# Graph attention with a mixture of experts: initial loads in another order, the output bias product one stage later, the edge mask in parts

## The edit

The weights and biases of q, k and v get a semaphore of their own and are loaded right after the first four graphs of x; the adjacency of those four graphs follows, then x of graphs 4 to 11. Wo, the gate's weights and the two broadcast biases come after these. The product bv @ Wo moves from step -3 to step -1, into another bank, and its addition to bo from step -2 to step 0. GpSimd adds the output bias to graph t in step t, not to graph t+3. The mask is made in six parts: graphs 0 to 3 in step -1, 4 to 11 in step 1, and the other 52 in four parts of 13 in steps 7 to 10, where it was 0 to 11 in step -1 and 52 at once in step 10.

```diff
-    X_START, X_FIRST = 4, 12
+    X_START, X_FIRST, MARKS = 4, 12, 4
...
-            for dst, src in ((wq_sb, wq), (wk_sb, wk), (wv_sb, wv), (wo_sb, wo), (gw_sb, gate_w)):
+            for dst, src in ((wq_sb, wq), (wk_sb, wk), (wv_sb, wv)):
+                sp.dma_start(dst[:, :], src).then_inc(s["proj_loaded"], 16)
+            for j, src in ((0, bq), (1, bk), (2, bv)):
+                sp.dma_start(bqkv[:, j:j + 1], src.rearrange("(p a) -> p a", a=1)).then_inc(s["proj_loaded"], 16)
+            sp.dma_start(aa[:, 0:X_START, :], adj_v[:, 0:X_START, :]).then_inc(s["adj_start_loaded"], 16)
+            sp.dma_start(xa[:, X_START:X_FIRST, :], x_v[:, X_START:X_FIRST, :]).then_inc(s["x_first_loaded"], 16)
+            for dst, src in ((wo_sb, wo), (gw_sb, gate_w)):
                 sp.dma_start(dst[:, :], src).then_inc(s["small_loaded"], 16)
-            for j, src in ((0, bq), (1, bk), (2, bv)):
-                sp.dma_start(bqkv[:, j:j + 1], src.rearrange("(p a) -> p a", a=1)).then_inc(s["small_loaded"], 16)
             for dst, src in ((bo_bc, bo), (gb_bc, gate_b)):
                 sp.dma_start(dst[:, :], src.rearrange("(a d) -> a d", a=1).to_broadcast([P, dst.shape[1]])
                              ).then_inc(s["small_loaded"], 16)
-            sp.dma_start(xa[:, X_START:X_FIRST, :], x_v[:, X_START:X_FIRST, :]).then_inc(s["x_first_loaded"], 16)
-            sp.dma_start(aa[:, 0:X_FIRST, :], adj_v[:, 0:X_FIRST, :]).then_inc(s["adj_first_loaded"], 16)
+            sp.dma_start(aa[:, X_START:X_FIRST, :], adj_v[:, X_START:X_FIRST, :]).then_inc(s["adj_first_loaded"], 16)
...
-                g = t + XT
+                g = t
                 if live(g):
                     if static(t) and g == 0:
                         pool.wait_ge(s["bias_done"], 1)
...
                 if static(t) and t == -XT:
-                    dve.wait_ge(s["small_loaded"], 16 * 10)
                     dve.wait_ge(s["parity_done"], 1)
                     v.tensor_scalar(pair_of[:, :], pair_of[:, :], QSCALE, None, ALU.mult)
+                    dve.wait_ge(s["proj_loaded"], 16 * 6)
                     v.tensor_copy(bv_cols[:, :], bqkv[:, 2:3].to_broadcast([P, P])).then_inc(s["const_dve"], 1)
-                if static(t) and t == -QKV:
+                if static(t) and t == 0:
+                    dve.wait_ge(s["small_loaded"], 16 * 4)
                     dve.wait_ge(s["bias_psum"], 1)
-                    v.tensor_tensor(bo_bc[:, :], bank[0][:, 0:D], bo_bc[:, :], ALU.add).then_inc(s["bias_done"], 1)
-                if static(t) and t == X_FIRST - 2:
-                    dve.wait_ge(s["adj_rest_loaded"], 16)
-                    mark_absent(X_FIRST, G)
+                    v.tensor_tensor(bo_bc[:, :], out_bank[:, 0:D], bo_bc[:, :], ALU.add).then_inc(s["bias_done"], 1)
+                if static(t) and t == 1:
+                    dve.wait_ge(s["adj_first_loaded"], 16)
+                    mark_absent(X_START, X_FIRST)
+                if static(t) and 0 <= X_FIRST - 2 - t < MARKS:
+                    part = t - (X_FIRST - 1 - MARKS)
+                    if part == 0:
+                        dve.wait_ge(s["adj_rest_loaded"], 16)
+                    mark_absent(X_FIRST + part * (G - X_FIRST) // MARKS, X_FIRST + (part + 1) * (G - X_FIRST) // MARKS)
...
                 if static(t) and t == -1:
-                    dve.wait_ge(s["adj_first_loaded"], 16)
-                    mark_absent(0, X_FIRST)
+                    dve.wait_ge(s["adj_start_loaded"], 16)
+                    mark_absent(0, X_START)
...
                 if live(t):
                     if static(t):
-                        pe.wait_ge(s["mask_done"], 1 if t < X_FIRST else 2)
-                        pe.wait_ge(s["bias_done"], 1)
+                        pe.wait_ge(s["mask_done"], 1 if t < X_START else 2 if t < X_FIRST else 2 + MARKS)
                     absent_edges(0)
...
-                if static(t) and t == -XT:
+                if static(t) and t == -1:
                     pe.wait_ge(s["const_dve"], 1)
-                    mm(bank[0][:, 0:D], bv_cols[:, :], wo_sb[:, :], start=True, stop=True).then_inc(s["bias_psum"], 1)
+                    pe.wait_ge(s["small_loaded"], 16 * 4)
+                    mm(out_bank[:, 0:D], bv_cols[:, :], wo_sb[:, :], start=True, stop=True).then_inc(s["bias_psum"], 1)
                 g = t + QKV
                 if live(g):
                     b = (k + QKV) % 2
+                    if static(t) and g == 0:
+                        pe.wait_ge(s["proj_loaded"], 16 * 6)
...
                 if live(t - 1):
+                    if static(t) and t == 1:
+                        pe.wait_ge(s["bias_done"], 1)
                     wait(pe, s["x2_done"], t - 1)
```

More of the change, by code:

```diff
@@ L190, in graph_attention_moe @@
         s = {n: sem(n) for n in (
-            "small_loaded", "x_start_loaded", "x_first_loaded", "x_rest_loaded",
+            "proj_loaded", "small_loaded", "adj_start_loaded", "x_start_loaded", "x_first_loaded", "x_rest_loaded",
             "adj_first_loaded", "adj_rest_loaded", "experts_loaded",
@@ L460, in step @@
                         wait_apart(pool, s["experts_loaded"], 16 * 4)
-                        wait_apart(pool, s["mask_done"], 2)
+                        wait_apart(pool, s["mask_done"], 2 + MARKS)
                     g_.tensor_copy(w12_hi[:, piece], w12_sb[:, piece]).then_inc(s["w12_hi_done"], 1)
```

## The computation

```python
h = layernorm(x)
q, k, v = heads(h @ Wq + bq), heads(h @ Wk + bk), heads(h @ Wv + bv)
scores = where(adj > 0, q @ k.T / sqrt(16), -9e15)
x = x + (softmax(scores) @ v) @ Wo + bo
h = layernorm(x)
probs = softmax(h @ gate_w + gate_b)              # top 2 of 16, renormalised
x = x + sum_e dispatch[e] * ((silu(h @ w1[e]) * (h @ w2[e])) @ w3[e])
```

## Baseline

| | before |
|---|---|
| time, median of 3 runs | 648.94 us (648.52 to 651.19) |
| profiled execution, its own time | 648.24 us |
| its span in the trace | 646.5 us |
| TensorE matmul busy | 571.5 us (88%) |
| VectorE busy | 499.0 us (77%) |
| ScalarE busy | 448.6 us (69%) |
| GpSimd busy | 409.9 us (63%) |
| TensorE on the chain that ended last | 76% |

### Its profile

One profiled execution on the slowest core, in us unless ns is written; L12 is line 12 of the kernel. 1 busy time (PEld: TensorE's weight loads), 2 busy tenths in 40 slices (PEclk: granted clock), 3 DMA queues, 4 the chain that ended last, 5 costly groups with the idle time before them and its releaser, 6 DMA issues.

```text
span 646.5 us, 21041 instructions
## 1 busy us (share of the span) xinstructions
PE 571.5 (88%) x4692; PEld 490.7 (76%) x4693; DVE 499.0 (77%) x1854; ACT 448.6 (69%) x1922; POOL 409.9 (63%) x587
## 2 busy tenths in 40 slices
PE   3999899999999999999999779999989999999400
PEld 2788788887887887888888658889878898898300
DVE  3799999998998998999999767666656666666284
ACT  1799799998998998988998835556555565565200
POOL 4222878877687777777876676777656566657400
PEclk9999999999999999999999989999999999999755
DMA  6995000100010000000001312233433332222299
GB/s 160 291 328 161 25 25 24 33 28 26 19 33 23 21 25 27 25 26 25 25 25 49 71 42 72 83 102 108 111 100 91 91 87 78 79 70 70 78 387 321
DMA packets 55817, 56.02 MB, mean 87 GB/s; under 512 B 8608, under 2 KB 45224, under 8 KB 55745
## 3 DMA queue, kind: packets, MB, share of 16 engines
q1 hardware_dynamic: 47040, 38.34, 20.8%
q0 software_dynamic: 8704, 16.93, 7.9%
HBM read 33.00 MB, written 23.28 MB: 87 GB/s over the span
## 4 chain that ended last, share of the span: by engine, by line
PE 76%; DMA 7%; issue 6%; DVE 4%; ACT 3%; SPq 2%; POOL 1%; POOLq 0%; ACTq 0%; DVEq 0%
PE bank L1058 16%; PE bank L1210 8%; PE bank L1066 8%; PE bank L1079 5%; PE bank L1197 5%; PE bank L1199 4%; PE bank L1202 4%; PE bank L1051 4%; PE bank L1221 4%; DMA w_sb<-expert_rows 4%; PE bank L1148 3%; PE bank L1169 2%; PE bank L1008 2%; PE bank L1114 2%; PE bank L1158 2%
## 5 line engine op out<-in xcount | busy, mean ns | idle before, releaser
L898 ACT ACTIVATE probs<-bank,neg_max 128x128 f32<-128x128 f32 x512 | 182.5, 376 | 13.6 <-DVE neg_max L686 12.3
L471 POOL DMA_INDIRECT expert_rows<-probs,tile_in x144 | 139.9, 972 | 72.8 <-issue 54.3
L434 POOL DMA_INDIRECT slots<-rows,slot x128 | 133.9, 1046 | 38.5 <-issue 37.5
L1058 PE MATMUL bank<-k_parity,q_pairs 128*128 128x256 f32 x512 | 134.6, 386 | 0.0
L826 DVE TENSOR_TENSOR q_pairs<-q_pairs,bank 128x256 f32<-128x256 f32 x144 | 60.6, 421 | 77.5 <-ACT q_pairs L965 76.9
L965 ACT ACTIVATE q_pairs<-bank 128x256 f32<-128x256 f32 x144 | 55.4, 385 | 86.0 <-PE bank L1202 84.9
L898 ACT ACTIVATION_READ_ACCUMULATOR probs<-bank,neg_max 128x1 f32 x512 | 109.4, 214 | 0.0
L1210 PEld LDWEIGHTS bank<-w_sb,probsT 128*128 128x128 f32 x576 | 86.7, 191 | 12.3 <-issue 0.2
L444 POOL TENSOR_TENSOR rstd<-var_eps,neg_half 128x2 f32<-128x2 f32 x71 | 51.1, 720 | 69.7 <-DVE var_eps L808 69.2
L1058 PEld LDWEIGHTS bank<-k_parity,q_pairs 128*128 128x128 f32 x512 | 88.5, 193 | 7.4 <-issue 0.4
L686 DVE TENSOR_REDUCE neg_max<-bank 128x4 f32<-128x512 f32 x128 | 87.4, 683 | 1.5 <-PE bank L1058 1.4
(11 more groups left out here) (147 smaller groups left out, 1226.8 us busy)
## 6 DMA issues: line engine op xcount, KB each, us to landing
tile_in<-slots SPq DMA_DIRECT2D x144, 65.0 KB, 1.8
w_sb<-expert_rows SPq DMA_DIRECT2D x16, 512.0 KB, 8.1
w_sb<-in_L_ffn_w SPq DMA_DIRECT2D x2, 2048.0 KB, 19.1
out<-x_all SPq DMA_DIRECT2D x16, 256.0 KB, 6.5
expert_rows<-probs,tile_in POOLq DMA_INDIRECT x144, 2.3
slots<-rows,slot POOLq DMA_INDIRECT x128, 2.4
slots<-fill SPq DMA_DIRECT2D x17, 65.0 KB
adj_all<-in_adj SPq DMA_DIRECT2D x1, 768.0 KB, 8.6
```

Of the source, the lines that this page charges most:

```text
L434: g_.indirect_dma_start(out=xs, out_offset=bass.IndirectOffsetOnAxis(ap=slot[:, at, u, c:c + 1], axis=0), in_=rows[:, ring, c, :], in_offs ...
L471: g_.indirect_dma_start(out=ys, out_offset=bass.IndirectOffsetOnAxis(ap=tile_in[:, u, D + 1:D + 2].bitcast(I32), axis=0), in_=tile_out[:, ...
L898: ex = a.activation(probs[:, k % 2, head, :], score_bank[2 * (k % 2) + h][:, i * P:(i + 1) * P], ACT.Exp, bias=neg_max[:, k % 2, head:head ...
L1058: last = mm(at[:, 2 * j * P:2 * (j + 1) * P], q_pairs[:, k % 2, 2 * h + j, :], k_parity[:, k % 2, :, :].rearrange("p a n -> p (a n)"), sta ...
```

## Measured

The kernel now needs 0.75% less time.

The change took the kernel from 649.23 us (median of 6 runs, 647.66 to 651.19) to 645.17 us (644.0 to 647.71): 4.06 us less. The ratio on record is 0.9925 with a 95% interval of 0.9898 to 0.9953; the two medians alone give 0.9937. The forecast was 646.3.

A forecast was written before the change was run, and what follows sets the result against it. The prediction took the opening and the large mask's step to decide the time, with TensorE busy without a gap elsewhere. Its sum was 648.94 - 2.2 (opening) - 0.4 (masks) = 646.3 us, range 643.8 to 648.5.

The forecast's parts named there:

- The opening, forecast at 2.2: Start of the kernel: TensorE's second query product 3.8 us earlier, less about 1.6 given back to the gate bias's later landing.
- forecast 7.4: Opening, VectorE: constants formed at about 7.4 us, after the last projection bias is issued at about 3.7.
- forecast 12.3: Opening, queue: gate bias issued at about 6.6 us, behind 0.75 MB more, landing at an estimated 12.3.
- forecast 11.3 without the wait: Opening, TensorE: second query product could start at 11.3 us instead of 15.13, before counting the gate bias's landing.
- the price of the wait, forecast at 1.6: Opening, step -1: TensorE waits for the four small loads, giving back about 1.6 of the 3.8 us.
- The masks, forecast at 0.4: Large mask in four parts: 0.4 us back of TensorE's 2.21 idle, hardly more, as parts keep delaying query and key products.
- VectorE has only about half a microsecond to spare each: Steps taking the mask parts: VectorE busy 13.47 of 15.00 us, so little room for parts of about 1.04 each.
- parts mean more VectorE work: Large mask on VectorE: four parts of about 1.04 us, 4.2 together, against 3.62 for the undivided mask.
- the two stretches: The opening and the large mask's step: TensorE has no gap elsewhere, so time saved in either should reach the end.

The follow-up runs named there:

- the parts alone: The kernel before with only the mask of the last 52 graphs in four parts in steps 7 to 10: 648.54 us, ratio 0.9962.
- the opening alone: The change with the mask of the last 52 graphs undivided in step 10: 649.35 us, ratio 0.9997; without the second phase 384.72 us.

## Looking back

### Why the prediction was right, and which term was mis-sized

**The outcome and its main cause.** The kernel became 4.06 us faster by the medians (3.1 to 6.6 by the interval of the ratio). The main cause is that the attention steps end earlier. A mark that TensorE passes once per graph, the transposition of the softmax's reciprocals, stands 3.47 us earlier at graph 9 and 3.17 at the last graph. Two separate gains make up the 3.47. 2.26 us come from the opening: VectorE no longer stands 3.20 us until the gate bias lands before it forms its constants. 1.21 us come from the mask in parts: the one stall of 2.50 us in step 10 became 0.80, 0.44 and 0.05 in steps 8 to 10. With the second phase left out, the whole change was 2.85 us faster in time too. The forecast of 646.3 us was 1.1 above the measured 645.17, in its range.

**The opening, forecast at 2.2, measured at 2.26: the mechanism right, the size in part luck.** The mechanism was as described: the constants came at 7.36 (forecast 7.4), and the wait for the gate bias moved to TensorE, where it took back part of the gain. The gate bias landed at 12.55 (forecast 12.3). With TensorE's bias product waiting for Wo alone, the second query product came at 11.87 (forecast 11.3 without the wait), 3.26 earlier than before and not 3.8, and the mark of graph 0 2.22 us earlier still; that is the price of the wait, forecast at 1.6. The inner terms fit less well than the sum. The query product itself gained 1.45, not 2.2, because the bias product and the value product still follow the landing. The rest came from a term that the prediction did not have: TensorE's rate rose earlier, so that the second score products took 1.03 us, not 1.72. That these errors nearly cancel is luck, and so is the second digit: with the loads of the change the lead at graph 0 was 2.77 in the profile with the mask undivided, and 2.68 and 3.36 in two with the second phase left out, against the kernel before cut alike.

**The Trainium skill on the queue.** "DMA: Bandwidth & Descriptors", in "Queues, rings and completion order", says that each DMA engine consumes the descriptors of a ring in ring order, though completion is not first in, first out for the issuing engine as a whole. The traces fit the first half: with the broadcasts put ahead of it, x of graphs 4 to 11 took 7.1 us from issue to landing, where it took 4.3 with the change; and behind 0.75 MB more, the gate bias took 5.8, where it took 5.0, a smaller difference than such landings vary by.

**The masks, forecast at 0.4, measured at 1.21: this is the term that was mis-sized.** The step that failed is "VectorE has only about half a microsecond to spare each", read from 13.47 us busy of 15.00. Under load a step needs less than that busy time: the parts in steps 9 and 10 started 5.3 us apart on a VectorE without gaps, and 0.94 of that was the part, which leaves about 4.36 of 5.20. The spare time is thus about 0.84, not 0.53. A likely reason, not shown by itself, is that the records overlap: a part's lasts 1.02 us, but the next instruction starts 0.94 after it. The first part cost TensorE nothing at all; the part in step 8, which also routes and has no room, was the dearest (0.80), and the next, which inherits the lag, cost 0.44. With the parts in steps 6, 7, 9 and 10 instead, they cost about 0.6 together, not 1.29; the time did not tell the two apart. The forecast that parts mean more VectorE work held (four of 1.02 against one of 3.62); that they would give back hardly anything did not.

**What the prediction did not see: time saved early need not reach the end.** It took TensorE to be busy without a gap outside the two stretches, so that what they save would show in the time. The second phase is not so: in its first 20 us before, TensorE was busy for 14.32 us. With the opening of the change and the mask undivided the kernel took 649.35 us, ratio 0.9997, though TensorE stood 2.77 us earlier at graph 0 and still 2.05 at the last graph; in that profile it took 281.25 us from there to the end, where it took 278.40 before. The profiled execution with the whole change lost 2.57 us there in the same way. With the parts alone the kernel took 648.54, and its lead at the last graph was 1.45. So the two halves add up to the end of the attention steps (2.05 and 1.45, against 3.17 together), and not in the time.

**A lead can also be lost at the undivided mask.** In one profile, with the bias product waiting for Wo alone and the mask undivided, TensorE's clock was granted at 0.51 for 3.40 us behind the stall of 2.21 us, and step 10 took 9.34 us, not 7.70. "TensorE: Matmul & The Clock Gate" of the Trainium skill, in "HAM oscillation — how this bites in real kernels", describes a kernel in which TensorE waits for a load, its clock is throttled, and the next work starts cold. The trace agrees in that one profile, where the wait is for VectorE; four others with the same undivided mask, the kernel before among them, show the stall and no drop in step 10. With the second phase left out, the opening alone gave two runs of 383.1 and 383.3 us and two of 386.1 and 386.6 at a lower mean clock, and the whole change four within 382.4 to 383.0. So some runs lose about 3 us where there is no second phase to lose it in.

**What stays open.** Why the opening shows in the time when the mask is in parts and hardly when it is not is not settled. That a drop behind the stall of step 10 takes the gain in the runs that were only timed is argued from their mean clock, not shown, and the profile of the full kernel with the opening alone lost its lead in the second phase instead. There the first 20 us behind the last graph had a granted clock of 0.91 before and of 0.66 to 0.74 in the profiles of all seven other full kernels, with the mask in parts or not. The kernel before was thus profiled in one of its better executions, at a mean clock of 0.967. Of its 50 timed runs beside the experiments 15 had a mean clock of 0.964 or more, of 32 with the mask in parts 5, and of 22 with the change's loads and the undivided mask none. Whether an earlier arrival brings the lower clock no run here settles. Nor is it seen where the change's other five runs, 1.0 to 3.7 us shorter than its profiled one, gained that.

**The chances.** Faster by over 0.5% was given 0.35 and within 0.5% 0.58. The ratio's 0.75% lies on the less likely side, and the mis-sized masks are part of the reason: 2.26 us alone would be 0.35%, the marks' 3.47 are 0.53%. What makes up the rest is open.

### What to carry to other kernels

One semaphore for many loads makes the first user wait for the last load. Give the first user its own, and order the queue so that the next load needed does not become the wait instead: with the old order of the loads only 1.20 of the 2.26 us of lead was left, and a third wait, of the bias product on loads that it does not read, still cost 2.2 us. Before a long instruction is cut up and spread, take the spare time of the engine from the distance of its steps when it is saturated, not from its busy share, and keep the pieces out of the steps that have other extra work. A stall of TensorE can cost more than its length: the undivided mask cost 2.5 us in four profiles and 4.1 in a fifth. And follow a lead to the end of the stage and then to the end of the kernel: here a lead of 2.05 us at the end of the attention steps was not in the time.

### What the runs showed of the hardware

- TensorE idle for 2.21 us in one profile was followed by 3.40 us at a granted clock of 0.51; in four other profiles, that of before among them, the same idle time was not.
- The landing of a small broadcast load in the opening varies widely between executions with the same loads: the gate bias released VectorE at 9.03, 10.65 and 10.86 us in three profiles with the loads of before, and its product on TensorE at 10.77 and 12.69 in two with those of the change. The lead at graph 0 varied by up to 1.1 us, from 2.26 to 3.36.
- VectorE's busy durations overlap: a part lasts 1.02 us in its record but delays the next instruction by 0.94.
- In the opening of before the granted clock reads 1.00 throughout, though four score products took 1.91 and 1.72 us there and 1.03 later. With the loads in the order of before, behind 2.78 us of idle time, the same products took 1.91 us and the clock reads 0.50 at 16 to 18 us. A reading of 1.00 there did not go with the full rate.
